# Four buffers instead of two for the spread attention values, and three twelfths of the second FFN product moved in a fused graph-attention and FFN kernel

**Profile.** The page is one execution under the profiler, slowest core; times in us unless marked ns, Lnnn a source line. Parts: engine busy times, 40 slices in busy tenths (PEclk is TensorE's granted clock), DMA queues, the critical chain, the costliest instruction groups (busy, mean ns, idle before and its releaser), DMA issues.

```text
span 1807.0 us, 47408 instructions
## 1 busy us (share of the span) xinstructions
PE 1741.4 (96%) x18873; PEld 1014.4 (56%) x18873; DVE 1110.9 (61%) x3191; ACT 926.7 (51%) x1681; POOL 727.7 (40%) x992
## 2 busy tenths in 40 slices
PE   6789999999999999999999999999999999999989
PEld 3554655656455565655656465565655656465554
DVE  6775765747656574765747566574765757476550
ACT  4546455454554546455454555546455454545532
POOL 3234444444343433434444433443434343433422
PEclk9879999999999999999999999999999999999989
DMA  5310101001010100101001010100101000010000
GB/s 167 84 40 11 40 20 35 24 12 35 16 40 20 36 14 12 40 21 35 24 11 35 16 40 20 35 17 13 36 21 40 20 22 24 16 40 19 15 14 18
DMA packets 70797, 54.05 MB, mean 30 GB/s; under 512 B 47418, under 2 KB 70548, under 8 KB 70548
## 3 DMA queue, kind: packets, MB, share of 16 engines
q1 hardware_dynamic: 70548, 50.60, 9.9%
HBM read 25.01 MB, written 12.58 MB: 21 GB/s over the span
## 4 chain that ended last, share of the span: by engine, by line
PE 90%; SPq 4%; DVE 2%; DMA 2%; issue 1%; ACT 0%; POOL 0%; DVEq 0%; ACTq 0%
PE psum L1289 51%; PE psum L1355 18%; PE psum L1603 5%; SPq L445 4%; PE psum L1466 2%; DMA vB<-space_v 2%; PE psum L1592 2%; PE psum L1371 2%; PE psum L1493 1%; PE psum L1297 1%; PE psum L1645 1%; PE psum L1477 1%; PE psum L1618 1%; PE psum L1326 1%; PE psum L1564 1%; PE psum L1636 1%
## 5 line engine op out<-in xcount | busy, mean ns | idle before, releaser
L519 POOL TENSOR_TENSOR hT_lo<-space_g,hT_hi 128x512 f16<-128x512 f32 x192 | 221.8, 1155 | 355.0 <-ACT hT_hi L654 355.0
L1289 PE MATMUL psum<-space_n,w_hi 128*128 128x512 f16 x1152 | 344.6, 381 | 1.8 <-DVE space_n L945 1.6
L1355 PE MATMUL psum<-w_hi,hT_hi 128*128 128x384 f16 x768 | 251.0, 327 | 0.0
L1355 PE MATMUL psum<-w_hi,hT_lo 128*128 128x384 f16 x768 | 250.3, 326 | 0.6 <-issue 0.3
L1355 PE MATMUL psum<-w_lo,hT_hi 128*128 128x384 f16 x768 | 250.3, 326 | 0.0
L511 POOL TENSOR_TENSOR rstd<-ve,minus_half 128x1 f32<-128x1 f32 (+1 forms) x192 | 116.3, 606 | 324.7 <-DVE neg_mean L927 322.4
L653 ACT ACTIVATE space_g<-psum,vecs 128x512 f32<-128x512 f32 x192 | 131.9, 687 | 170.6 <-PE psum L1289 170.4
L1289 PE MATMUL psum<-space_n,w_lo 128*128 128x512 f16 x576 | 218.9, 380 | 0.0
L1289 PEld LDWEIGHTS psum<-space_n,w_hi 128*128 128x128 f16 x1152 | 107.7, 98 | 127.3 <-issue 3.3
L1018 DVE TENSOR_TENSOR space_u<-psum,space_u 128x768 f16<-128x768 f32 x64 | 59.5, 950 | 152.5 <-ACT space_u L719 152.4
L1009 DVE TENSOR_TENSOR space_p<-psum,mask 128x768 f32<-128x768 f32 x64 | 61.3, 958 | 127.5 <-PE psum L1466 127.5
(11 more groups left out here) (257 smaller groups left out, 3987.9 us busy)
## 6 DMA issues: line engine op xcount, KB each, us to landing
vB<-space_v SPq DMA_DIRECT2D x256, 49.5 KB, 2.0
xin<-x_dram SPq DMA_DIRECT2D x16, 768.0 KB, 4.9
out_dram<-resid SPq DMA_DIRECT2D x64, 192.0 KB, 1.9
hT_hi<-L_ffn_W_dram SPq DMA_DIRECT2D x4, 576.0 KB, 4.0
adj_in<-adj_dram SPq DMA_DIRECT2D x16, 128.0 KB, 4.7
hT_lo<-L_ffn_W_dram SPq DMA_DIRECT2D x3, 576.0 KB, 3.9
hT_hi<-L_gnn_Wv_dram SPq DMA_DIRECT2D x1, 576.0 KB, 5.9
hT_hi<-L_gnn_Wk_dram SPq DMA_DIRECT2D x1, 576.0 KB, 7.0
```

The source lines that it names most:

```text
L519: pl.tensor_tensor(hT[1][:, m, :], gel[m % 2][:, :], hT[0][:, m, :], ALU.subtract)\
L1289: last = pe.matmul(o, lhs(k, a), rhs(k, b), start=(n == 0), stop=(n == total_ - 1))
L1355: last = pe.matmul(bank(6 + t % 2, width=D), hT[a][:, m, t * P:(t + 1) * P], w_2[b][:, m, :], start=(n == 0), stop=(n == 3 * HC - 1))
```

**Timings so far.**

| | us |
|---|---|
| median of 3 runs | 1815.67 |
| lowest, highest | 1811.9, 1816.84 |
| the profiled execution, its own time | 1808.79 |
| its span (first to last instruction) | 1807.0 |
| PE busy in the span | 1741.4 (96%) |
| turn_probs(0) of group 3 and of group 4 start at | 394.88, 503.23 |
| DVE, ACT, POOL busy | 1110.9, 926.7, 727.7 |

**Computes.**

```python
# x: (128, 64, 384), adj: (128, 64, 64); 12 heads of 32
y = layernorm(x)
q, k, v = heads(y @ Wq + bq), heads(y @ Wk + bk), heads(y @ Wv + bv)
s = q @ k.T / sqrt(32) + beta * adj
s = where(adj > 0, s, -9e15)
x = x + merge(softmax(s) @ v)                        # the part the change touches
# second layer: layernorm, a router that picks 10 nodes of 64 for attention, mixes the rest
n = layernorm(x, g1, b1); score = sigmoid(n @ Wr + br)
h = x + where(picked, attention(n) @ Wo + bo, mix(n, score) @ Wm + bm)
out = x + h + gelu(layernorm(h, g2, b2) @ W1 + bf1) @ W2 + bf2     # FFN, 384 -> 1536 -> 384
```

**Modification.**

`vB` gets four buffers, one a tile, each with its own semaphore; `start_v` spreads all four tiles, and the two spreads inside the group with their waits for `pv_ps` are gone. `weigh(t)` waits for its own tile's semaphore. In `FILL` one twelfth each is taken from places 1 (before weigh(0)), 3 (before weigh(2)) and 4 (before weigh(3)), and one each is added at places 5 (after turn_nh(0)), 16 and 18. The sum stays 48.

```diff
-        vB = sb("vB", [P, 2, 2, 2, 2 * VROW], F16)
+        vB = sb("vB", [P, TILES, 2, 2, 2 * VROW], F16)
...
-        FILL = [8, 4, 0, 4, 3, 5, 1, 0, 3, 3, 6, 5, 2, 0, 0, 0, 1, 0, 1, 2]
+        FILL = [8, 3, 0, 3, 2, 6, 1, 0, 3, 3, 6, 5, 2, 0, 0, 0, 2, 0, 2, 2]
...
-                        sp.dma_start(vB[64 * e:64 * e + 64, t % 2, :, b, e * VROW:(e + 1) * VROW],
+                        sp.dma_start(vB[64 * e:64 * e + 64, t, :, b, e * VROW:(e + 1) * VROW],
                                      v_stage[64 * b:64 * b + 64, :, t, e * VROW:(e + 1) * VROW])\
-                          .then_inc(s[f"vB_in{t % 2}"], 16)
+                          .then_inc(s[f"vB_in{t}"], 16)
...
             def start_v(g):
                 sp.wait_ge(s["v_lo"], count(g, TILES, TILES))
                 sp.wait_ge(s["ones_set"], count(g, 2, 2))
-                spread_v(0)
-                spread_v(1)
+                for t in range(TILES):
+                    spread_v(t)
...
-                for t in range(2, TILES):
-                    sp.wait_ge(s["pv_ps"], count(g, TILES, t - 1))
-                    spread_v(t)
...
-                    pe.wait_ge(s[f"vB_in{t % 2}"], count(g, 128, 64 * (t // 2 + 1)))
+                    pe.wait_ge(s[f"vB_in{t}"], count(g, 64, 64))
```

More of the change, by code:

```diff
@@ L273, in gnn_ffn_kernel @@
             f1_bias_set rows_in bm_rows same_set ident_set
-            x_in adj_in_ stats1 norm1 y_ready t1_ps yT_hi yT_lo k_ps k_hi k_lo v_ps v_hi v_lo vB_in0 vB_in1
+            x_in adj_in_ stats1 norm1 y_ready t1_ps yT_hi yT_lo k_ps k_hi k_lo v_ps v_hi v_lo vB_in0 vB_in1 vB_in2 vB_in3
             q_ps q_hi q_lo mask0_set ones_set xbv_set qB_clear p2z_clear adj_used s_ps s_read p_shift p_exp
@@ L1491, in weigh @@
                                 col = slice((b * PAIRS + a) * NODES, (b * PAIRS + a + 1) * NODES)
-                                rhs = vB[:, t % 2, j, b, :].rearrange("p (e k) -> p e k", e=2)[:, :, a * VW:(a + 1) * VW]
+                                rhs = vB[:, t, j, b, :].rearrange("p (e k) -> p e k", e=2)[:, :, a * VW:(a + 1) * VW]
                                 last = pe.matmul(o, pT[t % 2][i][:, col], rhs, start=(n == 0), stop=(n == 2))
```

**Estimate beforehand.** PE, busy 96%, bounds the kernel, with its waits for vB largest. 22.1 - 2.0 + 2.5 + 2.4 + 0.5 + 0.8 = 26.3 us gives 1782.5 or 1789.4; 1788 was taken, forecast 1784 to 1792 (0.60), range 1780 to 1799.

**After the run.** Faster: a run takes 1.6% less time than it did.

The changed kernel takes 1784.53 us (median of 4 runs, 1783.55 to 1786.08); the kernel before took 1814.05 us beside it (4 runs, 1811.90 to 1816.84). The ratio is 0.9837, with a 95% interval of 0.982 to 0.9855: 1.6% faster. The profiled execution took 1784.65 us with a span of 1782.6, so the span is 24.4 us shorter than that of before. One of the ten runs of the kernel before that were timed beside the last four experiments took 2245.59 us at a granted clock of 0.747; it is in none of the ratios.

A forecast was written before the change was run, and what follows sets the result against it.

The forecast's parts named there:

- The waits for `vB` go: weigh of tiles 2 and 3: all sixteen DMAs issued early, so no weigh waits; 22.1 us removed.
- The corrections from the modelled end of a matmul to its start: Waits for vB in groups 1 to 15: 3.9 us added and 2.3 taken off 18.4, making 20.0 us.
- The new wait before turn_nh(0): Before turn_nh(0) in each loop group: some 0.15 us of waiting, about 2.0 us in all.
- the four narrow points: weigh(0), weigh(2), weigh(3) and turn_nh(0): the chain is close to DVE-bound there, each with about 0.1 us.
- the rival of a slower chain: From turn_probs to turn_nh(0): narrow points missed by 0.3 to 0.6 us in all, 1793 to 1797 us; chance 0.16.
- Place 18 and place 16: Before the transposes of rows and tile 1 of front_values: added twelfths cover 0.17 us gaps, 2.5 and 2.4 us.
- The last group: Group 15: PE waits on the norm of h at the end, so its last twelfth is free, 0.5 us.
- Group 0: First group, without twelfths: weigh(3) could start 1.1 us earlier, of which 0.8 us is gained.
- Fetches and DMAs at the branch: Loop's branch: instruction fetches share DMA engines with eight later spreads; 0 to 0.3 us a group, sum 22.1 at 0.3.
- the slower rival: Loop's branch: fetches queue behind sixteen DMAs, over 1.9 us a group; 1824 us at 2.5; chance 0.03.
- two bases: Whole kernel: 26.3 us off the profiled 1808.79 gives 1782.5; off the median 1815.67 it gives 1789.4.
- more comes back: Whole kernel: the 6.9 us between median and profiled run are landings and go too, 1782.5 or 1780 us; chance 0.16.

The follow-up runs named there:

- the last four experiments: Changed kernel with three buffers, 1785.16 us; tiles 2 and 3 spread later, 1784.66; that plus three twelfths before turn_nh(0), 1782.28; changed kernel unedited, 1784.60.
- The two kernels named under the late spreads: Kernel before with the new FILL and two buffers, 1826.87 us; changed kernel with the added twelfths of places 16 and 18 put at place 5, 1792.15 us.
- late spreads: Changed kernel with the copies of tiles 2 and 3 issued only when the scores of the group's second tile are done: 1784.66 us, ratio 0.9844 to before.
- second profile: Profile of the changed kernel run once more, unedited, on another chip: 1784.60 us, ratio 0.9846 to before.
- the changed kernel's second set: Timed runs of the changed kernel once more, unedited, on another chip: 1784.60 us (1783.92 to 1786.56).

**Why the prediction was right, and where it missed.**

The forecast of 1788 us, with its likeliest band of 1784 to 1792, holds the 1784.53 at its lower end; the mechanism is in the main the one forecast. The sum made against the profiled execution, 26.3 us, is 1.9 us more than the 24.4 of the spans. By its steps:

- **The waits for `vB` go.** None is left, and sixteen issues take 11.95 us, not the 10.4 that twice 5.16 gives. That costs weigh nothing, as they end 28 us ahead of the next group's first turn. (The prediction also took 0.65 us for each issue behind weigh(0); by its own, 6.29 us for eight, it was 0.79.) The removed time was taken as 22.1 us over 15 groups, 1.47 a group; the ledger has 1.54. The corrections from the modelled end of a matmul to its start were right in kind: the 21.6 us of the list of waits would be too little. The row of issues is not all of the delay, though. In the kernel before, tile 2 landed 7.8 to 8.05 us after turn_probs(0) in nine of the groups 1 to 14, and 8.5 to 8.9 in the other five, which are just those in which an instruction packet passed between 5.6 and 7.1. Four buffers take away both parts, whatever ties them together.
- **The new wait before turn_nh(0).** Forecast 0.12 to 0.15 a group, 2.0 in all; it is 0.28 in a group without a stall and 2.7 us in all. The chain was right to 0.02 us up to the end of ACT's normed(0) (POOL at 7.47, ACT at 8.48, forecast 7.45 and 8.47). Missed were 0.07 from ACT's end to PE's start, 0.15 us where I took 0.08, and 0.05 as PE was free at 9.06, not 9.1. Weigh(2) and weigh(3) came where they were drawn, 6.59 and 8.36 (6.58, 8.36). Three of the four narrow points held, and turn_nh(0) came 0.08 late (9.34 for 9.26), so the rival of a slower chain fell.
- **Place 18 and place 16.** 0.17 each was forecast; 0.22 and 0.23 it is. Each place had a second gap of 0.06 us behind the first (the second of the three transposes, and tile 2 of front_values). Without the two twelfths 5.4 us come back, as the experiment showed.
- **The last group.** Forecast 1.34 for the weighing, 0.17 and 0.5: 2.0. It gained 1.35: its landings had been early before (turn_nh(0) at 11.71, where the mean is 12.06), and of the 0.5 at its end most did not come.
- **Group 0.** Counted from turn_probs(0), weigh(3) did move 1.08 us up. Group 1 begins 0.6 us earlier, where 0.8 was forecast; but its start moves by 3.5 us between the profiles with the clock of the first 180 us, so neither number is confirmed.

The waits of group 0, in the order weigh(2), weigh(3), turn_nh(0), for the earlier trace rows:

```profile
63.12 0.76 PE L1490 MATMUL psum<-vB,space_u 128*64 128x66 f16 x36 [0.95 <-DVE space_u L1015]
64.99 0.76 PE L1490 MATMUL psum<-vB,space_u 128*64 128x66 f16 x36 [1.10 <-DVE space_u L1015]
66.01 0.87 PE L1294 MATMUL psum<-const,space_n 128*128 128x128 f32 x3 [0.27 <-ACT space_n L722]
```

- **Fetches and DMAs at the branch.** The 0 to 0.3 us a group of the prediction is 0.10 as a mean, at most 0.54 in one group. It entered the sum as nothing, which is the step that missed by 1.5 us. The eight late DMAs are the likely cause of most of it: with them moved away it fell to 0.48 and 0.86 us in two profiles, from 1.96 and 2.10. The two kernels named under the late spreads, 1.19 us without such DMAs and 1.26 with them, keep it from being shown for the whole. A fetch took 0.10 to 0.19 us more there, not the 5 us of eight DMAs. The Trainium skill (DMA: Bandwidth & Descriptors, Queues, rings and completion order) says that a DMA engine switches between the queues that have work after each packet. By that rule a fetch never stands behind all of the spreads, and the size in the trace agrees. So the slower rival named the right place, but not the size: it needed 1.9 us a group, nineteen times what was found.
- **A stall that no step had.** In seven groups PE stands still 0.08 to 0.60 us inside the twelfths before weigh(2), released by nothing that the profile shows. Group 2 of the changed kernel has the longest:

```profile
290.25 0.33 PE L1352 MATMUL psum<-w_lo,hT_hi 128*128 128x384 f16 x1
291.01 0.32 PE L1352 MATMUL psum<-w_hi,hT_lo 128*128 128x384 f16 x1 [0.43 <-issue]
```

  Before the change eight groups had such stalls, of 0.14 to 0.41 us, but under the wait for `vB`, where they cost nothing. This is the other part that the sum lacked: 1.9 us before weigh(2), of which the place of turn_nh(0)'s wait takes all but 0.07 us in a group with a stall of 0.3. Together the wait and these stalls come to 0.31 a group (4.4 us in fourteen), against the 2.0 of the sum for fifteen. The trace says what they go with. In each group of the changed kernel the first instruction packet starts either 0.7 to 1.5 us after turn_probs(0), and then there is no stall, or 3.4 to 4.1 us after it, and then there is one: all seven of the changed kernel's groups 1 to 14 with a late packet have a stall, none of the other seven has; in its second profile it is nine of nine and none of five, in the kernel before eight of nine and none of five. Over all ten profiles 64 of the 69 loop groups with a late packet have a stall of 0.03 us or more, and none of the 71 others has. In the kernel with four buffers and the old table the packet was late in one group only. PE goes on 1.2 to 1.6 us after the late packet has passed (packets that end at 4.37 to 4.71 give stalls of 0.08 to 0.09, ends of 4.66 to 4.86 stalls of 0.30 to 0.35, the end at 4.99 the one of 0.60). So PE seems to wait there for its instructions; no experiment moved the packets, and what makes one start early or late was not tested. The Trainium skill (Runtime: NRT & Kernel Launch, Instruction fetch mechanics) says that an engine fetches its next instructions in blocks of 16 KiB, one after the other. The packets here agree in size (two are 0.03 MB in the rows above).
- **Which base.** The median fell by 29.5 us, the span by 24.4. The prediction took the mean of two bases, 1782.5 and 1789.4, and a little more. The runs of before that were timed beside the experiments have spans of 1808.4 to 1808.9 where the granted clock of the whole span is 0.987, and 1809.4 to 1814.2 at 0.984 to 0.986; the changed kernel's second set has 1782.0 to 1782.7 at 0.987 or 0.988 and 1784.6 at 0.983. At the higher clock, with the profiled 1807.0, they differ by 24.3 to 26.9 us. The rest of the 29.5 goes with the clock: three of the four runs in each set of the changed kernel are at 0.987 or 0.988, and of the 18 runs of before beside the experiments only two. Whether that is chance or comes of the change no run shows. So at the higher clock at most 2.5 of the 6.9 us of the rival "more comes back" were found. The prediction had no term for the clock and none for the "little more", so that its 1788 came within 3.5 us of the median is in part luck.

How the clock moves the start, in the changed kernel and then in the one with late spreads, 60 to 80 and 80 to 100 us (both have begun some 700 matmuls by 80; columns: stretch, its length, then PE, PEld, DVE, ACT, POOL busy, PEclk, DMA share, GB/s):

```profile
60.00:80.00 20.00, 14.65 (x180) 9.80 (x178) 16.14 (x49) 14.36 (x31) 10.11 (x14) 0.77 0.30 77
80.00:100.00 20.00, 18.34 (x182) 13.49 (x182) 13.16 (x58) 10.84 (x24) 6.44 (x8) 0.91 0.21 61
```

```profile
60.00:80.00 20.00, 15.87 (x184) 10.76 (x180) 16.26 (x49) 14.10 (x30) 10.10 (x14) 0.66 0.27 77
80.00:100.00 20.00, 19.02 (x124) 14.07 (x125) 10.95 (x48) 8.91 (x20) 6.43 (x8) 0.77 0.21 60
```

A mean of 0.91 or 0.77 is a mix of the two levels, 2.4 and 1.2 GHz. In the 20 us ahead PE had stood still for 5.4 us in the first kernel and 4.1 in the second. From 80 to 100 the first kernel does 182 matmuls, the second 124.

**What to carry to other kernels.**

When a transfer waits for a buffer and then is issued in a row of many, count the issues: the last one's start, not its landing, may be most of the delay, and a buffer more moves all of it to where nobody waits. Work out the chain that comes next from the durations in the trace, down to the last 0.1 us, and put cover only where a wait is left; the same move of cover was worth 2 to 5 us with the new buffers and cost 11 to 16 us with the old, by groups 1 to 14 and by the spans or medians. Work that is kept beside a wait also hides small stalls: when the wait goes, they have to be in the sum.

**What the runs showed of the hardware.**

- A spread, a DMA of 64 partitions with 4 segments each, costs SP 0.64 to 0.92 us to issue as the mean of a row (in the loop, and in group 15, eight took 5.1 to 6.6 us, four 2.5 to 3.7, sixteen 10.7 to 12.7). Eight took 5.5 to 6.6 us right behind weigh(0) and 5.1 to 5.3 at the split of the next group's values.
- PE stalls at the loop's branch by 0.1 to 0.57 us in 2 to 8 of 14 groups. Where twelve or sixteen SBUF-to-SBUF DMAs are issued in a row that reaches the branch, the sum over the groups is 1.26 to 2.10 us (six profiles); where eight are, which have landed before it, 0.45 to 1.19 (four profiles). Instruction packets take 1.15 to 1.25 us there in the former, 1.06 to 1.12 in the latter.
- Far from the branch too PE stands still without a wait that the profile shows, up to 0.60 us once in 1 to 10 of 14 groups, and only in groups whose first instruction packet started some 2 us later than in the others.
- A matmul that waited for ACT started 0.15 us after ACT's row had ended (506.27 to 506.42), where I had taken 0.08.
